# One block for the middle stage and the experts, the row store moved behind unit 2's first loads, additions by half units, no queue drain at block close

## What was changed

- The middle stage and the experts stand in one block, without a barrier between them. TensorE and now GpSimd wait at the beginning of the experts for `routing.combined`, and the end of the clearing of the table waits for its own memset (`filled`).
- All blocks are closed without draining GpSimd's DMA queue.
- SyncE issues the store of the rows after the load of unit 2's rows and of the first half of its gate-and-up weights, ahead of the second half.
- GpSimd waits for each half of a unit's `y` ahead of that half's additions, not for both ahead of all.
- ScalarE evicts the second half of unit u-2 ahead of the copy of the down weights' high part, not after it.

```diff
-        block = ctx.enter_context(nc.Block())                    # first stage
+        block = ctx.enter_context(nc.Block(no_gpsimd_drain=True))
...
-def latent_attention(nc, io, rows, mean, rstd, ident, weights, norms, routing, experts_weights):
+def latent_attention(nc, block, io, rows, mean, rstd, ident, weights, norms, routing, experts_weights):
...
-        block = ctx.enter_context(nc.Block())
         NTILE = ROWS // P
...
         pool.wait_ge(self.cleared, 16 * self.CLEARS)
         pool.memset(lent, 0.0).then_inc(self.filled, 1)
+        pool.wait_ge(self.filled, 2)
...
-def experts(nc, io, rows, routing, ident, weights, stage, halves, norms, out):
+def experts(nc, block, io, rows, routing, ident, weights, stage, halves, norms, out):
...
-        block = ctx.enter_context(nc.Block())
...
                 if there(u + 1):
                     load_bias(u + 1, 1 - p, expert)
                     weights.load_down(sp, u + 1, expert)
-                if isinstance(u, int) and u == 0:
-                    sp.wait_ge(biased, NTILE // 2)
-                    sp.dma_start(out.rearrange("(t b) s d -> (b s) t d", b=2), rows[:, :, :]).then_inc(out_stored, 16)
                 if there(u + 2):
                     load_x(u + 2, p, first_row)
                     for half in range(2):
                         weights.load_gate_up(sp, u + 2, half, expert)
+                        if u == 0 and half == 0:
+                            sp.wait_ge(biased, NTILE // 2)
+                            sp.dma_start(out.rearrange("(t b) s d -> (b s) t d", b=2), rows[:, :, :])\
+                              .then_inc(out_stored, 16)
...
             def add(u):
-                pool.wait_ge(s["y"], 2 * (u + 1))
                 if u:
                     pool.wait_ge(added, additions(u))
                 for j in range(TILES[u]):
+                    if j % (TILES[u] // 2) == 0:
+                        pool.wait_ge(s["y"], 2 * u + 1 + j // (TILES[u] // 2))
                     pool.indirect_dma_start(flat, bass.IndirectOffsetOnAxis(ap=token[u % 4][:, j:j + 1], axis=0),
                                             y[u % 3][:, j, :], None, bounds_check=ROWS - 1, oob_is_err=False,
                                             compute_op=ALU.add).then_inc(added, 16)
 
+            pool.wait_ge(routing.combined, 1)
             pool.memset(offered[:, :, :], 0.0).then_inc(offered_zero, 1)
...
                     if it == 0:
                         need(act, "down", u, back=2, per=2)
-                        weights.down_high(act, u, p)
                         if there(u - 2):
                             evict(u - 2, p, 1)
+                        weights.down_high(act, u, p)
...
-        latent_attention(nc, io, rows, mean, rstd, ident, attention_weights, norms, routing, weights)
-        experts(nc, io, rows, routing, ident, weights, stage, halves, norms, out)
+        with nc.Block(no_gpsimd_drain=True) as block:
+            latent_attention(nc, block, io, rows, mean, rstd, ident, attention_weights, norms, routing, weights)
+            experts(nc, block, io, rows, routing, ident, weights, stage, halves, norms, out)
```

## The program it belongs to

```python
x = x + xattn(ctx_1024, layernorm(x), ...)          # first stage
x = x + attn(layernorm(x), ...)                     # middle stage
x = x + ffn(layernorm(x), ...)                      # experts

def ffn(hidden_states, router_weight, router_bias, gate_up_proj, gate_up_proj_bias, down_proj, down_proj_bias):
    x = hidden_states.reshape(-1, D)                # 2048 x 256
    logits = x @ router_weight.T + router_bias      # E = 8
    topk_logits, topk_idx = jax.lax.top_k(logits, 4)
    combine = zeros((N, E)).at[arange(N)[:, None], topk_idx].set(softmax(topk_logits))
    gate_up = einsum('nd,ejd->nej', x, gate_up_proj) + gate_up_proj_bias   # 2 * I = 1024
    gate, up = split(gate_up, 2, axis=-1)
    gate = minimum(gate, 7.0)
    up = clip(up, -7.0, 7.0)
    act = (up + 1.0) * gate * sigmoid(1.702 * gate)
    out = einsum('nei,edi->ned', act, down_proj) + down_proj_bias
    return einsum('ned,ne->nd', out, combine)
```

## Baseline

| | |
|---|---|
| median of 3 runs | 1282.7 us (1277.51 to 1285.39) |
| the profiled execution | 1282.15 us, span 1280.4 us |
| mean granted TensorE clock | 0.969 |
| busy over the span | PE 93%, DVE 72%, ACT 65%, POOL 30% |
| 960 to 1230 us | PE busy 266.71 us of 270, granted clock 1.00 |
| 845 to 875 us | PE busy 7.52 us of 30, granted clock 0.50 |
| 905 to 960 us | PE busy 48.23 us of 55, granted clock 0.91 |
| 1230 to 1280 us | PE busy 30.46 us of 50, POOL 28.20 us, granted clock 0.85 |

### Its profile

How to read it: one execution, slowest core, us unless ns; L and a number is a source line. 1 busy time by engine, 2 the same in 40 slices (tenths; PEclk the granted TensorE clock), 3 DMA queues, 4 the chain that set the end, 5 groups by cost and what they waited for, 6 DMA issues and landing times. The chain is left out here.

```text
span 1280.4 us, 24412 instructions
## 1 busy us (share of the span) xinstructions
PE 1185.0 (93%) x7917; PEld 1067.1 (83%) x7917; DVE 918.9 (72%) x1652; ACT 833.4 (65%) x1465; POOL 383.6 (30%) x413
## 2 busy tenths in 40 slices
PE   7999999999999999999888999937799999999993
PEld 6989999999999999998667777735689889888983
DVE  2477778777777777776647777763688888888882
ACT  2377877878777887877645445513477777767672
POOL 2000000000000000000022455453066686676675
PEclk9999999999999999999989999957899999999997
DMA  4598999999989966565110111122465576576543
GB/s 169 178 270 245 247 248 244 252 239 252 249 243 246 244 207 188 180 196 150 49 50 5 47 50 49 42 89 72 157 158 158 135 171 169 148 173 160 152 114 35
DMA packets 103989, 205.77 MB, mean 161 GB/s; under 512 B 18665, under 2 KB 45553, under 8 KB 103922
## 3 DMA queue, kind: packets, MB, share of 16 engines
q1 hardware_dynamic: 81010, 166.78, 43.2%
q0 software_dynamic: 22912, 38.17, 15.1%
HBM read 164.93 MB, written 42.12 MB: 162 GB/s over the span
## 5 line engine op out<-in xcount | busy, mean ns | idle before, releaser
L493 DVE TENSOR_TENSOR n_lo<-n_raw,n_hi 112x1024 fp32r<-112x1024 f32 x128 | 156.2, 1220 | 14.9 <-ACT n_hi L368 14.7
L631 PE MATMUL ps_m<-v_hi,w_hi 128*128 128x256 f32 x512 | 150.4, 294 | 4.6 <-DVE w_lo L498 4.6
L498 DVE TENSOR_TENSOR w_lo<-ps_v,w_hi 128x512 fp32r<-128x512 f32 x128 | 87.7, 685 | 89.3 <-ACT w_hi L380 89.3
L1475 POOL DMA_DIRECT2D r_xs<-a_bias_row x40 | 24.5, 612 | 411.1 <-PE ps_s L598 411.1
L631 PE MATMUL ps_m<-v_lo,w_hi 128*128 128x256 f32 x512 | 145.1, 283 | 0.0
L631 PE MATMUL ps_m<-v_hi,w_lo 128*128 128x256 f32 x512 | 145.1, 283 | 0.0
L598 PE MATMUL ps_s<-halves,g_hi 128*128 128x404 f32 x512 | 141.5, 357 | 0.2 <-DVE halves L488 0.2
L1814 POOL DMA_INDIRECT out<-e_y,e_token x64 | 116.9, 1827 | 80.0 <-ACT e_y L1867 60.4
L368 ACT ACTIVATE n_hi<-n_raw 112x1024 fp32r<-112x1024 f32 x128 | 135.1, 1055 | 1.1 <-DMA n_raw<-ctxN 1.1
L1888 ACT ACTIVATE stage<-e_ps_u,e_gub 128x512 f32<-128x512 f32 (+1 forms) x96 | 59.3, 618 | 113.9 <-PE e_ps_u L2029 71.0
L488 DVE TENSOR_TENSOR halves<-stage,halves 128x1616 fp32r<-128x1616 f32 x64 | 117.8, 1840 | 14.7 <-ACT halves L361 14.7
(11 more groups left out here) (282 smaller groups left out, 3383.1 us busy)
## 6 DMA issues: line engine op xcount, KB each, us to landing
stage<-ctxT SPq DMA_DIRECT2D x64, 808.0 KB, 7.0
n_raw<-ctxN SPq DMA_DIRECT2D x64, 448.0 KB, 5.9
n_raw<-ctxN SPq DMA_DIRECT2D x64, 384.0 KB, 7.1
e_gu_raw<-gu SPq DMA_DIRECT2D x48, 512.0 KB
r_xs<-a_bias_row POOLq DMA_DIRECT2D x40, 514.0 KB, 4.7
e_dn_raw<-dn SPq DMA_DIRECT2D x24, 512.0 KB, 3.6
e_x_raw<-r_xs SPq DMA_DIRECT2D x16, 514.0 KB, 5.0
rows<-ws_w SPq DMA_DIRECT2D x4, 1024.0 KB, 7.0
```

Source lines behind the costliest of these rows:

```text
L493: dve.tensor_tensor(n_lo[b][:, :, :], n_raw[c % 2][:, :, b, :], n_hi[b][:, :, :].bitcast(F32), ALU.subtract).then_inc(n_lo_done, 1)
L498: dve.tensor_tensor(w_lo[c % 2][:, :, :, b, :].rearrange("p h k q -> p k h q"), ps_v[b][:, :].rearrange("p (k h q) -> p k h q", k=CT, h=2) ...
L631: mm = pe.matmul(ps_m[:, 0:D], x[:, h, k, :, :], y[:, ft, :], start=c == 0 and h == 0 and k == 0 and i == 0, stop=c == CH - 1 and h == 1 a ...
```

## Measured

Run time went down by 1.5%.

The changed kernel took 1263.37 us (median of 4 runs, 1262.81 to 1266.37), the kernel before 1283.89 us (4 runs): ratio 0.9854, 95% interval 0.9817 to 0.9892. It is faster, by 1.5%: the ratio is one of means, and the means differ by 18.7 us, the medians by 20.5. The profiled execution took 1266.37 us, the longest of the four and 3.0 us above their median; its span is 1264.5 us.

The account below looks back on a forecast made before the run. TensorE was taken to bound the kernel in the experts, busy almost throughout between 960 and 1230 us. Savings of 4 + 10.3 + 4.7 = 19 us led from 1282.7 to 1263.7 us, range 1256 to 1272.

Parts of the forecast that it names:

- the place of the row store: Before unit 2's transposes: the load issued some 10 us before need, so TensorE's wait and low-clock loss go; 10.3 us saved.
- the transposes' share: At unit 2, after TensorE's idle time: the low clock made the transposes take 0.24 us more, counted within the 10.3 us.
- the weights of unit 2, now queued behind the store, would arrive late: Strongest rival, unit 2 or 3: TensorE waits 10 us, tail gain lost; 1279 or 1286 us; within 1% 0.16, slower 0.02.
- The seam: Between last scatter and experts: first load of the scattered rows issued at about 865.5 us instead of 869.49; 4 us saved.
- the landing of the scatters: At the seam: SyncE waits only for the scatters; two weight loads share DMA engines, so issue at about 865.5, not 863.
- The tail: Last three units' additions follow one another; starting at the first half of unit 21's output moves the end by 4.7 us.
- the earlier eviction of the second half: In the tail: keeps the third addition from waiting; no size of its own given.
- The drain at the end: Missing queue drains: at most 1 us gained, counted as 0.

## Looking back

### Why the prediction came close, and which steps of it missed

The kernel was forecast at 1263.7 us and took 1263.37 us (ratio to before 0.9854, interval 0.9817 to 0.9892). The sum was close because its misses ran against each other, and that the two figures lie 0.3 us apart is luck besides: the forecast started from 1282.7 us, the median of three runs, and took off 19 us; the median of all four runs before is 1283.89 us, and the medians differ by 20.5 us, the means by 18.7, the stretches named below by 19.0.

**Main cause: the place of the row store.** SyncE issued the 2 MB store of the rows ahead of the loads of unit 2. That held the load of unit 2's rows back until the last of the eight bias steps had ended (901.38 us), and then store and load shared the DMA engines: the load took 8.59 us. TensorE stood idle for 8.11 us before unit 2's transposes, and from 911.2 to 917.1 us its granted clock was 0.56. SyncE's timeline before:

```profile
901.40 0.40 SPq L1791 DMA_DIRECT2D out<-rows  x1
902.60 1.30 SPq L1781 DMA_DIRECT2D e_x_raw<-r_xs  x1
```

and after:

```profile
890.80 0.34 SPq L1780 DMA_DIRECT2D e_x_raw<-r_xs  x1
...
900.68 0.40 SPq L1794 DMA_DIRECT2D out<-rows  x1
```

The load now goes 11.5 us ahead of the transposes (902.25), where the forecast had some 10, and the idle time is gone; the granted clock from 902.2 to 905.7 us is 1.00. Moved alone, with everything else as before, it took the stretch from unit 0's to unit 4's transposes from 69.49 to 58.55 us and the kernel to 0.9913 of the time before; put back alone into the changed kernel, it brought 8.06 us of idle time and a stretch of 70.04 us back, and the kernel took 1277.72 us. The forecast gave this 10.3 us; the two traces show 11.5. Of these 0.8 lie in unit 0, ahead of the store, where the clock rose one group of matmuls earlier in the changed kernel's profile (1.69 us for a group that took 2.46); nearly all the rest is the 8.11 us of idle time, and behind it 2.56 us for a product of six matmuls that took 1.40 without it, 2.15 for the next instead of 1.39, and 1.11 for the transposes instead of 0.60. The forecast had the transposes' share at 0.24 us, half of the 0.51. The forecast feared most that the weights of unit 2, now queued behind the store, would arrive late; they did not: between 905 and 960 us of the changed kernel TensorE was busy 54.25 of 55 us, at a granted clock of 1.00.

**The seam: right in kind, put down to two causes in one, and too large.** The forecast was 4 us for the end of barrier and drain, all of it from an earlier issue of the first load of the scattered rows. The stretch from the last scatter's issue to unit 0's transposes fell from 12.47 to 9.46 us, and to 8.56 to 9.07 us in the five further kernels without a drain. The step that was mis-sized is the landing of the scatters: the load of the rows was expected to be issued 4.2 us behind the start of the last scatter's issue, it went at 6.1 us (864.34 to 870.43), and at 4.6 to 5.5 us in the five further kernels. The issue therefore came only 2.1 us sooner than before (8.2 us); the other 0.9 us of the 3.0 is the load itself, which took 3.33 us where it had taken 4.20, and that the forecast did not have. The DMA engines were busy for 0.96 of the time from 865 to 870 us, with two weight loads among the work. And it is the drain that cost: with two blocks and a barrier but no drain the stretch was 8.87 us and the barrier held GpSimd 0.92 us, where barrier and drain had held it 7.26. With drains and barrier kept and only the store moved it was 13.00 us.

**The tail: 4.7 us forecast, 3.6 measured.** The additions of unit 21 start when the first half is there, as forecast, but the sum let them start nearly at the moment of the eviction's end (1251.16 less 1246.30 us is 4.86, of which it took 4.7). In the trace there are 0.89 us between (1236.71 to 1237.60), as there had been 0.83 before. With whole units of additions and the copy ahead of the eviction, the stretch from unit 22's transposes to the last addition is 60.05 us, with both parts changed 56.36. The forecast gave the earlier eviction of the second half a part in this, of keeping the third addition from waiting; with half-unit additions but the copy ahead of the eviction the stretch is 56.49 us, so that part was worth 0.1 us.

**The drain at the end: counted 0, at most 1, measured 2.5.** From the end of the last addition's issue to the end of the span it was 5.08 and 5.00 us in the two kernels with drains and 2.37 to 2.57 us in the six without. It is the drains and not the number of blocks: with two blocks and no drain it was 2.52 us. GpSimd waits for its additions to land before the block closes, and still the drain has its price.

**Not foreseen: the steady state became slower.** Three units, one period of the experts, take 45.61 us instead of 45.33, so 18 units lose 1.64 us. Half-unit additions, and evictions that come earlier, start GpSimd's additions earlier, and some now fall upon a clip of VectorE. In the changed kernel VectorE's clip (L1938) and GpSimd's addition (L1815) beside it:

```profile
980.53 0.72 DVE L1938 TENSOR_SCALAR stage<-stage 128x512 f32<-128x512 f32 x1
984.30 0.72 DVE L1938 TENSOR_SCALAR stage<-stage 128x512 f32<-128x512 f32 x1
```

```profile
979.92 1.61 POOL L1815 DMA_INDIRECT out<-e_y,e_token  x1 [0.30 <-ACT e_y L1869]
...
983.73 1.55 POOL L1815 DMA_INDIRECT out<-e_y,e_token  x1 [0.30 <-issue]
```

The same clip in the kernel before, and GpSimd beside it:

```profile
991.75 0.41 DVE L1936 TENSOR_SCALAR stage<-stage 128x512 f32<-128x512 f32 x1
995.51 0.42 DVE L1936 TENSOR_SCALAR stage<-stage 128x512 f32<-128x512 f32 x1
```

```profile
991.23 1.05 POOL L1831 DMA_INDIRECT e_offered<-r_shares,e_token  x1 [0.31 <-issue]
...
995.36 1.61 POOL L1814 DMA_INDIRECT out<-e_y,e_token  x1 [0.30 <-issue]
```

Twelve of the changed kernel's 50 clips of 512 columns between 950 and 1230 us took 0.69 to 0.72 us, none of the 50 of before. With either part undone alone some clips stayed long and three units took 45.57 or 45.76 us; with both undone no clip was long (0.49 us at most) and three units took 45.38. That the two parts cause the loss is shown.

How it reaches TensorE can be read from the traces. Between the transposes of units 6 and 21 TensorE waits noticeably once in three units, for VectorE's low half of the next rows (`halves`). The wait before, then after:

```profile
1001.43 0.73 PE L2029 MATMUL e_ps_g<-halves,e_gu_hi 128*128 128x512 f32 x2 [0.56 <-DVE halves L1947]
```

```profile
990.46 0.73 PE L2031 MATMUL e_ps_g<-halves,e_gu_hi 128*128 128x512 f32 x2 [0.80 <-DVE halves L1949]
```

The chain after, towards that wait, runs through both of the long clips:

```profile
980.53 0.73 DVE stage L1938
...
984.39 0.64 DVE stage L1938
...
990.46 1.68 PE e_ps_g L2031 x6
```

The five waits of this kind add up to 2.7 us before and 3.9 us after, which is 1.2 of the 1.4 us that these five periods lost; with both parts undone they are 2.8 us again. The clips took 24.1 us in the five periods before, 26.3 after and 24.2 with both undone. Their sum does not set the loss alone: with whole units of additions, but the eviction early, the clips took 26.3 us as well, yet each wait was 0.94 to 0.97 us and three units took 45.76, so it counts where the long clips fall. No run kept the early additions and freed the clips of them.

The Trainium skill, page "SBUF — State Buffer", section "SBUF: two separate sides", says that GpSimd and VectorE share a pair of SBUF ports under an exclusive lock, which a VectorE instruction in a two-port mode takes and the one that starts first keeps for its whole length; the page "VectorE: DVE Perf Modes", section "Mode 2×_2P", puts a float32 `tensor_scalar` from SBUF to SBUF, as this clip is, in such a mode. The trace agrees that the two get in each other's way (0.72 us instead of 0.42). It differs from a lock held over the whole instruction, though: a clip that began 0.61 us into an addition of 1.61 us ended 0.28 us before it, and one that began 0.15 us into an addition was not slowed at all. The lengths of GpSimd's records are rough, but both clips lie well inside theirs. The measurement decides.

The terms, forecast against measured: seam 4 and 3.0, store 10.3 and 11.5, tail 4.7 and 3.6, drain at the end 0 and 2.5, steady state 0 and -1.6. That is 19 against 19.0. The 2.3 us that the profiled start was later, and 0.8 us up to the last scatter, hide 3 of these in the comparison of the two spans (15.9 us).

### What to carry to other kernels

Look in a queue that issues in its program's order for a large transfer that waits for late data and stands ahead of loads that could go at once; moving it behind them costs nothing if what now queues behind it has slack, and its price is the idle time plus the lower clock behind it. Ask of a barrier between stages which of its parts costs: here a drain of GpSimd's queue did, not the meeting of the engines, and it is paid at the end of the kernel too. Work off the critical path that starts earlier can fall upon another engine's instructions; read the duration of the same instruction in both traces, not only who waits for whom.

### What the runs showed of the hardware

- A drain of GpSimd's queue is not free when GpSimd has already waited for all its DMAs to land: about 2.5 us at the end of the span (5.0 and 5.1 us with it, 2.4 to 2.6 without).
- Between 950 and 1230 us of the eight traces a VectorE clip of 128x512 from SBUF to SBUF took 0.41 or 0.42 us by itself, but 0.69 to 0.72 us when it began 0.57 to 0.63 us into GpSimd's issue of an indirect addition, and 0.58 to 0.64 us when it began 0.65 to 1.16 us into one. Clips that began 0.11 to 0.16 us into one were not slowed; those that began with it, or 1.65 to 1.70 us into a long one, took 0.45 to 0.49 us.
- The issue of an indirect gather can do it too: clips that began 0.61 to 0.63 us into one took 0.60 or 0.61 us, while clips that began up to 0.53 us into one stayed at 0.41 or 0.42.
- The start of the kernel, up to the first clearing of the table, lay between 95.04 and 99.07 us in eight profiles, while everything from there to the last scatter stayed within 766.0 to 767.0 us. A difference of 2 or 3 us between two profiled runs, or two medians of a few runs, says little here; stretches cut at the same events of two traces say more.
